# The scan's weights loaded, and their norms made, in the phase of the projections

### Which function is being tuned?

```python
x = x + 0.5 * ffn(layernorm(x))
x = x + attn(layernorm(x))          # qkv, scan, project
x = x + 0.5 * ffn(layernorm(x))

# attn
qkv = silu(x @ W_qkv); q, k = q / |q|, k / |k|
lr = softplus(x @ W_lr + b_lr + BASE_LR_INV)
w0n, w1n, w2n = (norm(w, axis=1) for w in (w0b, w1b, w2b))   # of the first weights
def step(w0, w1, w2; qi, ki, vi, lr0i, lr1i, lr2i):
    gate = ki @ w0; hb = ki @ w2; dhidden = vi @ w1.T
    # gradients, newtonschulz5 of each, added to w0, w1, w2
    w0 = w0 / (norm(w0, axis=1) + 1e-5) * w0n        # the same for w1 and w2
    oi = silu(qi @ w0) * (qi @ w2) @ w1
out = rmsnorm(scan(step)) * onorm_w @ W_proj
```

### What was edited?

The scan's weights, transposed weights and norms get buffers that live through `qkv` and `scan`. SyncE issues all sixteen weight transfers in `qkv`, behind the first two blocks' loads and ahead of its loop. VectorE and GpSimd make the norms at the end of `qkv`. In `scan`, SyncE issues all keys, values and rows first, then all queries; the norm's steps at its start, with the waits on them, are gone.

```diff
--- before.py
+++ after.py
@@ -1307,7 +1307,7 @@
                 combine(k, 1)
 
 
-def qkv(nc, t, new_sem, x1, w_qkv, b_lr, turned_out, rows_out):
+def qkv(nc, t, new_sem, x1, w_qkv, b_lr, turned_out, rows_out, fast, fast_w, fast_wT):
 
 
 
@@ -1341,6 +1341,7 @@
         rate_exp = sb("rate_exp", [P, TPB, RATES])
         rate_ln = sb("rate_ln", [P, TPB, RATES])
         rate_pos = sb("rate_pos", [P, TPB, RATES])
+        norm2_of_fast = sb("norm2_of_fast", [P, 3 * HEADS])
         pad = sb("pad", [P, 1])
 
         qk_ps = [pb(f"qk{n}") for n in range(2)]
@@ -1370,6 +1371,8 @@
         rates_done = sem("rates_done")
         act_own = sem("act_own")
         dve_own = sem("dve_own")
+        fast_norm2 = sem("fast_norm2")
+        fast_norm = sem("fast_norm")
         block = ctx.enter_context(nc.Block())
 
 
@@ -1415,6 +1418,10 @@
             sp.dma_start(w[:, :, :], w_qkv.rearrange("p (k n) -> p k n", k=KK)).then_inc(w_in, 16)
             sp.dma_start(bias[:, :], b_lr.to_broadcast([P, RATES])).then_inc(w_in, 16)
             load(1, 1)
+            for p in range(UNITS):
+                for bb in range(2):
+                    sp.dma_start(fast.wT[:, p, :, 2 * bb:2 * bb + 2, :], fast_wT).then_inc(fast.loaded[p], 16)
+                    sp.dma_start(fast.w[:, p, :, 2 * bb:2 * bb + 2, :], fast_w).then_inc(fast.loaded[p], 16)
             with sp.Fori(0, NBLK // 2 - 1) as it:
                 two = sp.snap(it * 2)
                 for j in range(2):
@@ -1453,6 +1460,9 @@
             lengths(first, 0)
             lengths(first, 1)
             over_blocks(pool, body)
+            pool.wait_ge(fast_norm2, 1)
+            nc.gpsimd.tensor_tensor(fast.w_norm[:, :], norm2_of_fast[:, :], t.half[:, 0:3 * HEADS], ALU.pow)\
+                .then_inc(fast_norm, 1)
 
         @block.scalar
         def _(act):
@@ -1615,9 +1625,19 @@
                     measure(nxt, 1)
                 rates(b)
             over_blocks(dve, body, [own], [2 * QKV_VECTOR_STEPS])
-
-
-def scan(nc, t, new_sem, cols_in, rows_in, w_init, wT_init, o_out):
+            dve.wait_ge(fast.loaded[0], 16 * 4)
+            for k in range(3):
+                own.link(V.tensor_tensor(xn[:, 0:2, :].rearrange("p a (b d) -> p (a b) d", d=P),
+                                         fast.wT[:, 0, k], fast.wT[:, 0, k], ALU.mult))
+                ins = V.tensor_reduce(norm2_of_fast[:, k * HEADS:(k + 1) * HEADS],
+                                      xn[:, 0:2, :].rearrange("p a (b d) -> p (a b) d", d=P), AX.X, ALU.add)
+                if k < 2:
+                    own.link(ins)
+            ins.then_inc(fast_norm2, 1)
+            dve.wait_ge(fast_norm, 1)
+
+
+def scan(nc, t, new_sem, cols_in, rows_in, fast, o_out):
 
 
 
@@ -1636,9 +1656,7 @@
         def sem(name):
             return new_sem(f"scan_{name}")
 
-        w = sb("w", [P, UNITS, 3, HEADS, P])
-        wT = sb("wT", [P, UNITS, 3, HEADS, P])
-        w_norm = sb("w_norm", [P, 3 * HEADS])
+        w, wT, w_norm = fast.w, fast.wT, fast.w_norm
         cols = sb("cols", [P, UNITS, QKV])
         rows = sb("rows", [P, UNITS, 2 * D + RATES])
         o = sb("o", [P, UNITS, D])
@@ -1672,9 +1690,7 @@
         def heads(ap):
             return ap.rearrange("p (h d) -> p h d", h=HEADS)
 
-        w_loaded = [sem(f"w_loaded{p}") for p in range(UNITS)]
-        w_norm2 = sem("w_norm2")
-        w_norm_done = sem("w_norm_done")
+        w_loaded = fast.loaded
         loaded = [sem(f"loaded{p}") for p in range(UNITS)]
         q_loaded = [sem(f"q_loaded{p}") for p in range(UNITS)]
         o_stored = [sem(f"o_stored{p}") for p in range(UNITS)]
@@ -1793,9 +1809,7 @@
 
             for p in range(UNITS):
                 load_kv(p, p * CHUNKS)
-                for bb in range(2):
-                    sp.dma_start(w[:, p, :, 2 * bb:2 * bb + 2, :], w_init).then_inc(w_loaded[p], 16)
-                    sp.dma_start(wT[:, p, :, 2 * bb:2 * bb + 2, :], wT_init).then_inc(w_loaded[p], 16)
+            for p in range(UNITS):
                 load_q(p, p * CHUNKS)
 
             def next_kv(u, n):
@@ -1822,9 +1836,6 @@
         @block.gpsimd
         def _(pool):
             twelve = t.half[:, 0:3 * HEADS]
-            pool.wait_ge(w_norm2, 1)
-            nc.gpsimd.tensor_tensor(w_norm[:, :], small[:, 0, COLSUM, :], twelve, ALU.pow)\
-                .then_inc(w_norm_done, 1)
 
             def gates(u, n):
 
@@ -1905,7 +1916,6 @@
             act.sem_inc(o_done, UNITS)
             for p in range(UNITS):
                 act.sem_inc(o_stored[p], 16)
-            act.wait_ge(w_norm2, 1)
             over_chunks(act, {
                 "gates": gates, "grads01": grads01, "grads2": grads2, "squares": squares, "x0t": x0t,
                 "A": each("A", A_ps, AH, A_done, RT), "X1T": each("X1T", X1T_ps, X1T, X1T_done),
@@ -2128,11 +2138,6 @@
                 own.link(V.tensor_tensor(sg_, sig_, bank[u][0][:, 0:D], ALU.mult))
                 V.tensor_tensor(su_, sg_, bank[u][0][:, D:2 * D], ALU.mult).then_inc(q_su_done, 1)
 
-            dve.wait_ge(w_loaded[0], 16 * 4)
-            w0 = wT[:, 0, :, :, :].rearrange("p k h d -> p (k h) d")
-            own.link(V.tensor_tensor(w_sq[0], w0, w0, ALU.mult))
-            V.tensor_reduce(small[:, 0, COLSUM, :], w_sq[0], AX.X, ALU.add).then_inc(w_norm2, 1)
-            dve.wait_ge(w_norm_done, 1)
             over_chunks(dve, {
                 "gates": gates, "slopes": slopes, "totals": totals, "total_out": total_out,
                 "scale_G": scale_G, "AA": poly("AA", AA_ps, B_done), "AA1": poly("AA1", AA1_ps, B1_done),
@@ -2324,6 +2329,16 @@
         self.minus_half = sb("minus_half", [P, 16], F32)
 
 
+class Fast:
+
+
+    def __init__(self, nc, sb):
+        self.w = sb("fast_w", [P, UNITS, 3, HEADS, P], F32)
+        self.wT = sb("fast_wT", [P, UNITS, 3, HEADS, P], F32)
+        self.w_norm = sb("fast_w_norm", [P, 3 * HEADS], F32)
+        self.loaded = [nc.alloc_semaphore(name=f"fast_loaded{p}") for p in range(UNITS)]
+
+
 def macaron_block(nc, d):
 
     with ExitStack() as ctx:
@@ -2360,8 +2375,10 @@
 
         route_in = (d["pick"], d["route"], d["down_s"])
         run(mixed_ffn, "ffn1", *route_in, d["x"], x1, xs, ys, zeroed, d["ffn_w"])
-        run(qkv, x1, d["w_qkv"], d["b_lr"], by_block(cols), by_block(rows))
-        run(scan, cols, rows, d["w"], d["wT"], o)
+        with ExitStack() as both:
+            fast = Fast(nc, lambda name, shape, dt: both.enter_context(nc.sbuf_tensor(name, shape, dt)))
+            run(qkv, x1, d["w_qkv"], d["b_lr"], by_block(cols), by_block(rows), fast, d["w"], d["wT"])
+            run(scan, cols, rows, fast, o)
         run(project, by_block(o), x1, d["w_proj"], d["o_weight"], x2)
         run(mixed_ffn, "ffn2", *route_in, x2, d["out"], xs, ys, zeroed)
```

### Where does the old version spend its time?

How to read it: one execution, slowest core, us unless ns; L and a number is a source line. 1 busy time by engine, 2 the same in 40 slices (tenths; PEclk the granted TensorE clock), 3 DMA queues, 4 the chain that set the end, 5 groups by cost and what they waited for, 6 DMA issues and landing times. The chain is left out here.

```text
span 2320.4 us, 45077 instructions
## 1 busy us (share of the span) xinstructions
PE 2016.9 (87%) x15568; PEld 1338.4 (58%) x15568; DVE 1632.7 (70%) x3673; ACT 1182.5 (51%) x2232; POOL 796.8 (34%) x645
## 2 busy tenths in 40 slices
PE   6989998889996883898989889844899999889998
PEld 3646665556564552676777777634565665555655
DVE  6786676667874773788888888733568676666885
ACT  3543235553322772788888888721342334564322
POOL 3436740007642441223322233211231763003661
PEclk9999999999998995999999999967899999999999
DMA  4551118971211447111111110033020113995120
GB/s 173 203 175 58 57 41 192 214 191 47 62 34 51 163 154 254 35 47 48 41 41 43 52 41 24 13 132 114 19 64 27 39 50 90 211 213 129 53 65 25
DMA packets 249554, 213.82 MB, mean 92 GB/s; under 512 B 154252, under 2 KB 213204, under 8 KB 249392
## 3 DMA queue, kind: packets, MB, share of 16 engines
q1 hardware_dynamic: 226352, 173.82, 26.9%
q0 software_dynamic: 18432, 21.07, 3.2%
q10 hardware_dynamic: 4608, 16.78, 1.8%
HBM read 93.99 MB, written 113.34 MB: 89 GB/s over the span
## 5 line engine op out<-in xcount | busy, mean ns | idle before, releaser
L825 PE MATMUL ffn_gu<-ffn_x_hi,w_cut 128*128 128x512 bf16 x1920 | 614.8, 382 | 5.5 <-ACT ffn_sg L647 3.1
L647 ACT ACTIVATE ffn_sg<-ffn_gu 128x512 f32<-128x512 f32 x240 | 143.0, 596 | 538.8 <-PE ffn_gu L825 538.7
L1849 ACT ACTIVATE scan_arena<-scan_ps 128x512 bf16<-128x512 f32 (+4 forms) x640 | 329.4, 579 | 78.1 <-PE scan_ps L1920 50.6
L825 PE MATMUL ffn_gu<-ffn_x_lo,w_cut 128*128 128x512 bf16 x960 | 366.8, 382 | 0.0
L563 POOL DMA_INDIRECT ffn_arena<-ys,ffn_r_idx x192 | 206.4, 1075 | 457.4 <-DMA ys<-ffn_slot_temps 366.5
L863 PE MATMUL ffn_out<-w_cut,ffn_h_hi 128*128 128x256 bf16 x1920 | 327.7, 273 | 18.9 <-DVE ffn_h_lo L1164 18.3
L1149 DVE TENSOR_TENSOR ffn_su<-ffn_sg,ffn_gu 128x512 f32<-128x512 f32 x240 | 164.5, 686 | 216.0 <-PE ffn_gu L825 207.7
L825 PEld LDWEIGHTS ffn_gu<-ffn_x_hi,w_cut 128*128 128x128 bf16 x1920 | 190.4, 99 | 211.8 <-issue 11.0
L863 PE MATMUL ffn_out<-w_cut,ffn_h_lo 128*128 128x256 bf16 x960 | 261.8, 273 | 0.0
L1920 PE MATMUL scan_ps<-scan_arena 128*128 128x128 bf16 x2688 | 238.7, 220 | 13.6 <-ACT scan_arena L1849 9.5
L555 POOL DMA_INDIRECT xs<-ffn_arena,ffn_r_idx x192 | 197.8, 1030 | 128.4 <-issue 85.3
(11 more groups left out here) (255 smaller groups left out, 3830.3 us busy)
## 6 DMA issues: line engine op xcount, KB each, us to landing
ys<-ffn_slot_temps SPq DMA_DIRECT2D x128, 256.0 KB, 3.2
xs<-ffn_arena ACTq DMA_DIRECT2D x32, 512.0 KB, 2.8
cols<-qkv_cols SPq DMA_DIRECT2D x8, 1536.0 KB, 5.3
ffn_slot_temps<-ffn_w_dram SPq DMA_DIRECT2D x12, 768.0 KB, 5.1
rows<-qkv_rows SPq DMA_DIRECT2D x8, 1036.0 KB, 8.4
scan_rows<-rows SPq DMA_DIRECT2D x32, 259.0 KB, 2.9
scan_cols<-cols SPq DMA_DIRECT2D x32, 256.0 KB, 2.7
ffn_slot_temps<-down_s_dram SPq DMA_DIRECT2D x16, 384.0 KB, 3.5
```

The lines of the kernel that those rows point to most:

```text
L647: nc.scalar.activation(sg[:, f % 2, :], g_ps[f % 2][:, :], ACT.Silu)\
L825: ins = nc.tensor.matmul(out[:, :], w(v, f, a, kk), xp[:, b.j, kk, :], start=(kk == 0 and n == 0), stop=(kk == KK - 1 and n == 2))
L1849: return nc.scalar.activation(out, in_, ACT.Copy, scale=scale)
```

### How long did it take before?

| | us |
|---|---|
| time, median of three runs (2321.29 to 2322.97) | 2322.97 |
| the profiled execution's own time | 2322.16 |
| its span | 2320.4 |
| TensorE busy in the span | 2016.9 (87%) |
| VectorE busy in the span | 1632.7 (70%) |
| first load of `qkv` issued | 716.57 |
| last store of `qkv` issued | 884.47 |
| first load of `scan` issued | 893.36 |
| first product of `scan` on TensorE | 903.02 |

### What did the forecast say?

No engine was taken as saturated where the change acts; the kernel waits through the scan's start. Earlier products (5.5 us) plus the norm's wait (1.0 us) gave 6.5 us, so 2316.4 us, 8 in 10 between 2313.5 and 2319.8.

### Did it help?

Run time stayed within half a per cent, down by 0.43%.

The changed kernel took 2313.5 us, the median of six runs (2312.1 to 2314.09), against 2322.97 us (2321.29 to 2324.6). The ratio is 0.9957, with a 95% interval of 0.9947 to 0.9967, so it is faster by 7.7 to 12.3 us. In a later series with the same kernel before, that one's median was 2322.31 us over 18 runs, which makes the gain 8.8 us. The profiled execution's span went from 2320.4 to 2311.8 us.

What follows compares the result with a forecast made beforehand.

Steps and rivals of the forecast that it cites:

- The products start near 897.5, about 5.5 us earlier: At the scan's start, TensorE's first products wait for two transfers only, landing in 3 to 5 us: about 5.5 us gained.
- VectorE waited for the norm, so another 1.0 us goes: Before VectorE's first step of the scan's chunk, the wait from ScalarE's first copy (near 907.9) to 908.93 goes: 1.0 us.
- The norms run while the last store lands: At the projections' end, the norms, 5.9 us in the scan before, run beside the last store, off the path.
- The transfers delay the third block's load, but it still arrives in time: In the projections, sixteen weight transfers delay the third block's load, near 725, by perhaps 15 us, without making it late.
- A slow TensorE clock at the scan's start stays: At the scan's start, TensorE's slow clock was claimed to remain after the change; no size given.
- The strongest way to the other side: In the projections, 6.3 MB of weights hold up the first two blocks by 8 us or more, ending near 2325 us.

### Why the time fell by more than was forecast

The forecast was 2316.4 us, a gain of 6.6 us, with a range from 2313.5 to 2319.8. The measured 2313.5 us lies at its lower edge, and the ratio of 0.9957 times the median before, 2313.0 us, just below it. The direction and the mechanism were right, and the sum was too small by 2 to 3 us.

The main cause of the gain is that the scan's first products no longer wait for weights: from the scan's first load to them it took 9.66 us before and 3.46 us after, 6.2 us. With the transfers alone moved, the products started after 3.34 us and the kernel took 2315.22 us; with the norms alone moved, the products waited for weights as before and the kernel took 2318.68 us. The second cause is the stretch from those products to VectorE's first step, 5.91 us before and 3.58 us after, 2.33 us. Together these are 8.53 us, where the forecast had 6.5 us, 5.5 for the earlier products and 1.0 for the stretch behind them: the first was 0.7 us too small and the second 1.3 us. By the scan's first weight step (VectorE's first addition to the transposed weights) the gain is 8.86 us. That the weights' traffic slows the steps in between is no part of the gain: with the norms alone moved, the transfer engines were full until 922 us, and from VectorE's first step to the first weight step it took 40.29 us, against 40.44 us in the changed kernel.

**"The products start near 897.5, about 5.5 us earlier."** Right in kind, small by 0.7 us: measured from the scan's first load they started 6.2 us earlier. The forecast allowed 3 to 5 us for a transfer at the head of a longer queue, where the steady scan showed 2.9. The products started 3.05 us after the last transfer they need was issued, within 0.2 us of that median: the transfers behind hardly delayed the one at the head.

**"VectorE waited for the norm, so another 1.0 us goes."** This is the step that failed, the term that was mis-sized: the stretch shrank by 2.33 us. The forecast took ScalarE's part of the chain as it stood in the profile before, with its first copy ending near 907.9 us, and asked only what VectorE waited for beyond it. That wait it had about right: from ScalarE's first copy to VectorE's first step it took 1.36 us before and 0.41 us after, 0.95 us. But 1.28 us of ScalarE's own part was the load of the sigmoid's table, which the forecast left in the chain: in the profile before it starts at 905.99, released by the products, and in the changed kernel at 894.69, before there are any products. With one more wait put back on ScalarE, for the keys and rows that the products need anyway and so met by the time they start, the table load went back behind them (901.07 to 902.35), the first step came 1.46 us later and the kernel took 2315.51 us. In the kernel before, ScalarE had two waits ahead of its first sigmoid, one for the products and one for VectorE's sums of the weights; by the rows, the table load bore the wait for the products (it started before the sums were done, at 906.54), which leaves the other to the sigmoid. With one wait left, the table load bears none, as it starts before the products, and the sigmoid bears it. The place of the load followed this count in all six kernels that were profiled: behind the products in the three with two waits, at the start of the scan in the three with one. So the diff's plainest line, the one that drops ScalarE's wait, was worth more than the norm's arithmetic.

The Trainium skill's page "ScalarE: Activation LUTs", section "What ACT_TABLE_LOAD costs", gives about 1283 ns for the load and about 1380 ns more for a drain. The traces agree with the first, 1.28 us. Of the second nothing is seen here, where ScalarE was idle: the sigmoid starts 1.29 us after its table load does, and taking the load off the chain shortened the stretch from the products to VectorE's first step by 1.34 us, in two pairs of kernels (4.92 to 3.58 and 5.00 to 3.66 us).

**"The norms run while the last store lands."** Right: they ran from 883.26 to 889.91, and the scan's first load was issued at 894.32; the projections took 176.80 us in place of 176.79. But the move was not needed to hide them. With the norms made at the scan's start, on a buffer that does not hold ScalarE up, they were ready 0.33 us ahead of VectorE's first step, the kernel took 2311.31 us, and that step came 7.02 us after the scan's first load, as against 7.04 us with the change.

**"The transfers delay the third block's load, but it still arrives in time."** Right: the load went out at 737.62 rather than near 725, and the phase took no longer. The strongest way to the other side, transfers of weights that hold up the first two blocks, did not come about: from the projections' first load, the second block's first step started 21.19 us after the change and 22.57 us before it.

**"A slow TensorE clock at the scan's start stays."** Right: in the changed kernel, too, the granted clock was 0.50, the 1.2 GHz level, when the first products ran, and it rose for good only about 31 us after them (34 to 35 us before).

What the rows do not settle: the medians differ by 9.5 us, or 8.8 us against 18 runs of the kernel before (2322.31 us), and 8.86 us are accounted for at the first weight step. The remainder is within what phases that the change does not touch vary by (the first feed-forward layer took 715.0 to 717.6 us in six profiled executions).

### What carries over to other kernels?

When a wait at the start of a phase goes away, follow the whole chain behind it again instead of subtracting from the old one: an instruction that the old order forced into the chain, here a table load, may move out of it. Count the waits ahead of the first activation of a phase: with two, the load of its table was held here until the phase's first products were done, in two of three kernels although the other wait was already met, and with one it was not held. Whether this holds for other kinds of waits no run here shows. Work that waits for the same data as the critical chain, like the norms here, can be free as soon as that data comes early; check first whether it needs to move.

### What did the hardware show beyond that?

The granted TensorE clock after the phase change rises for good at one of two times. In the three kernels in which the table load stands behind the products (the one before, the changed one with one more wait on ScalarE, the one with only the transfers moved) that is 34 to 35 us after the first product; in the three with an early table load it is about 31 us after it. Until then it is 0.50, the 1.2 GHz level, but for one spell at the full clock in four of the six: a little over three microseconds, from 14 us after the first product in the three with an early table load, and from 3 to 4 us after it with only the transfers moved. In this last spell TensorE does nothing, so nothing is gained by it. Two stretches of that kernel:

```profile
core 0: us, PE busy (x) PEld busy (x) DVE busy (x) ACT busy (x) POOL busy (x), PEclk, DMA share, GB/s
900.00:902.00 2.00, 0.00 (x0) 0.00 (x0) 0.63 (x2) 1.49 (x4) 0.42 (x1) 1.00 0.98 348
902.00:904.00 2.00, 0.00 (x0) 0.00 (x0) 1.97 (x6) 0.00 (x0) 0.30 (x1) 0.84 0.02 8
```

Stretches of the kernel before, and then of the changed one:

```profile
core 0: us, PE busy (x) PEld busy (x) DVE busy (x) ACT busy (x) POOL busy (x), PEclk, DMA share, GB/s
...
934.00:936.00 2.00, 2.00 (x14) 1.21 (x14) 1.54 (x3) 1.11 (x1) 0.00 (x0) 0.50 0.00 0
936.00:938.00 2.00, 2.00 (x24) 1.40 (x21) 0.00 (x0) 0.16 (x1) 0.00 (x0) 0.52 0.00 0
```

```profile
core 0: us, PE busy (x) PEld busy (x) DVE busy (x) ACT busy (x) POOL busy (x), PEclk, DMA share, GB/s
908.00:910.00 2.00, 1.84 (x12) 1.43 (x14) 0.00 (x0) 0.67 (x3) 0.00 (x0) 0.50 0.04 8
910.00:912.00 2.00, 2.00 (x16) 1.34 (x12) 0.00 (x0) 1.58 (x2) 0.00 (x0) 0.52 0.54 136
912.00:914.00 2.00, 0.90 (x16) 0.66 (x14) 1.28 (x3) 0.94 (x3) 0.72 (x1) 1.00 0.40 127
914.00:916.00 2.00, 0.00 (x0) 0.00 (x0) 1.97 (x9) 0.00 (x0) 0.15 (x1) 0.83 0.00 0
916.00:918.00 2.00, 1.61 (x14) 1.61 (x16) 0.34 (x2) 0.00 (x0) 2.00 (x1) 0.50 0.00 0
928.00:930.00 2.00, 2.00 (x24) 1.45 (x21) 0.47 (x1) 0.09 (x1) 0.00 (x0) 0.76 0.00 0
```

Before, the clock is 0.50 through two stretches in which TensorE is busy throughout (2.00 of 2.00 us) and rises at their end. After, it is 1.00 at 912 to 914, behind two stretches in which TensorE was busy for 1.84 and 2.00 us, and 0.83 in the next, where TensorE does nothing; then it falls back to 0.50 and rises within 928 to 930. The later and the earlier rise come with 40.8 to 41.3 us and with 40.3 to 40.5 us from VectorE's first step to the first weight step, so if this difference is the clock's, the early spell and the earlier rise are worth an estimated 0.3 to 1.0 us; that the clock follows from the place of the table load is seen in six executions, one of each kernel, and was not tested further.
